# A decoder layer on one core: two stages reordered, a router's ranks shortened, and a block's rows ahead of weights in SyncE's queue

## What was changed

In the state space part, x|B is projected and copied before C, and `b_dot_c` of the next pair comes after the output matmuls. In the experts: PE waits for each half of the low weights by itself; the ranks need two matmuls, and the sums over the sequences before are made on DVE with three shifted additions (`counts`); scores and choice come ahead of stage 0, ranks, places, owners and shares in its middle; the low part of x moves from POOL to DVE and the split of the down weights from POOL to ACT (`round_dn`) and DVE (`rest_dn`); the turn of the next block comes one unit earlier, with its rounding and remainder; the evictions of y come after them. At the end mix and the additions of all tokens but the last two 128s go into the last stage, the last outputs get four banks, and the roots are made in three groups. In SP's queue rows(2) stands before the loop, and in the loop rows(j + 3) ahead of load(j + 4). The diff, cut:

```diff
 def copies(j):
     act.wait_ge(m_g, j * 2)
+    act.wait_ge(m_xp, j + 1)
+    act.wait_ge(m_yd, j * 2)
+    act.activation(bx_t[:, :, :], two(bx[:, :]), ACT.Copy).then_inc(m_x, 1)
     for q in range(2):
         act.wait_ge(m_cp, j * 2 + (q + 1))
         act.activation(c_t[:, 2 * q:2 * q + 2, :], two(bc[:, q, :]), ACT.Copy).then_inc(m_c, 1)
-    act.wait_ge(m_xp, j + 1)
-    act.wait_ge(m_yd, j * 2)
-    act.activation(bx_t[:, :, :], two(bx[:, :]), ACT.Copy).then_inc(m_x, 1)
...
         elif not last:
             project_cbx(j + 1)
-            b_dot_c(j + 1, 0)
...
         mm.then_inc(m_out, 1)
+        if c and not last:
+            b_dot_c(j + 1, 0)
...
     load(3)
+    rows(2)
     for j in range(NBLK):
+        if j + 3 < NBLK:
+            rows(j + 3)
         if j + 4 <= LASTW:
             load(j + 4)
-        if j + 2 < NBLK:
-            rows(j + 2)
         store(j)
...
-    def split_down(w):
...
+    ROOTS = ((0, 4), (4, 6), (6, 8))
...
 def gate_up(q, i):
     if i == 0:
-        pe.wait_ge(w_gl[c], 2 * (w // 2 + 1))
...
     for dst, s in ((gate_of(u), 0), (up_of(u), 1)):
+        if i == 0:
+            pe.wait_ge(w_gl[c], 2 * (w // 2) + s + 1)
...
-    pe.matmul(bx[0][:, 0:BATCH * E], upper[:, :], flat, start=True, stop=False)
-    for d in range(1, BATCH):
-        pe.matmul(bx[0][:, d * E:BATCH * E], ones[:, :], flat[:, 0:(BATCH - d) * E], start=False,
-                  stop=(d == BATCH - 1))
-    for b in range(BATCH):
-        mm = pe.matmul(bx[1][:, 0:E], ones[:, :], sel[:, b, :], start=(b == 0), stop=(b == BATCH - 1))
-    mm.then_inc(r_pf, 1)
+    pe.matmul(bx[0][:, 0:BATCH * E], upper[:, :], flat, start=True, stop=True)
+    pe.matmul(bx[1][:, 0:BATCH * E], ones[:, :], flat, start=True, stop=True).then_inc(r_pf, 1)
...
         gate_up(q, 1)
         if q:
             down(q - 1)
-        gate_up(q, 2)
+        else:
+            ranks()
         if 2 <= q <= NBLK:
             turn_block(q - 1)
+        gate_up(q, 2)
         gate_up(q, 3)
         gate_up(q, 4)
-        if q == 0:
-            ranks()
...
+def round_dn(w):
+    c = w % 2
+    act.wait_ge(e_dn[c], 16 * (w // 2 + 1))
+    if w >= 2:
+        act.wait_ge(f_d, outputs_before(2 if w == 2 else w))
+    act.activation(dn_hi[c][:, :, :], dn_raw[c][:, :, :], ACT.Copy).then_inc(w_dh[c], 1)
...
     round_h(IT * q + 1)
-    if ahead and q != 1:
+    if q == 0:
+        round_dn(0)
+    elif w <= LASTW:
         round_gu(w, 1)
+        round_dn(w)
+    gate(IT * q + 2)
+    if 2 <= q <= NBLK:
+        round_x(q - 1)
     if 3 <= q <= NBLK + 2:
         evict(q - 3, 0)
         evict(q - 3, 1)
-    gate(IT * q + 2)
     gate(IT * q + 3)
     round_h(IT * q + 2)
-    if 2 <= q <= NBLK:
-        round_x(q - 1)
...
+    if q == 0:
+        places()
+        owners()
+        rest_dn(0)
+        shares()
+    elif w <= LASTW:
+        rest_gu(w, 1)
+        rest_dn(w)
...
+    if last:
+        for b in range(2, 6):
+            mix(b)
+        for b in range(4):
+            add_last(b)
+    gated(IT * q + 2)
+    if 2 <= q <= NBLK:
+        rest_x(q - 1)
+    if last:
+        for b in range(4):
+            norm_stats(b)
     gated(IT * q + 3)
     rest_h(IT * q + 2)
+    if last:
+        mix(6)
+        mix(7)
+        norm(0)
...
```

More of the change, by code:

```diff
@@ L1599, in experts @@
         upper = sb("upper_e", [P, P])
+        counts = [sb(f"counts{i}", [P, 4 + BATCH, E]) for i in range(2)]
         ones = sb("ones_e", [P, P])
@@ L1765, in _ @@
                 pool.wait_ge(f_mh, 1)
[L1766 to L1771, removed]
+                for n, (lo, hi) in enumerate(ROOTS):
+                    pool.wait_ge(f_mv, hi)
+                    pool.tensor_scalar(ve[:, lo:hi], mv[:, lo:hi, 1], 1.0, LN_EPS, ALU.mult, ALU.add).then_inc(f_ve, 1)
+                    pool.wait_ge(f_ve, n + 1)
+                    pool.tensor_tensor(rstd[:, lo:hi], ve[:, lo:hi], mh[:, lo:hi], ALU.pow).then_inc(f_r, 1)
             @block.tensor
@@ L1803, in down @@
                         ts = slice(t * P, (t + 1) * P)
-                        if shared(q):
+                        if q == NG_ - 1:
+                            o = last_out(t)
+                            if t < 2:
+                                pe.wait_ge(f_acc, BATCH + 2 * t + 2)
+                            else:
+                                pe.wait_ge(f_xlo, NBLK)
+                        elif shared(q):
                             o = bd[t // 2][:, (t % 2) * DM:(t % 2 + 1) * DM]
@@ L1972, in rest_gu, with rest_dn @@
                                       ALU.subtract).then_inc(w_gl[c], 1)
+                def rest_dn(w):
+                    c = w % 2
+                    dve.wait_ge(w_dh[c], w // 2 + 1)
+                    dve.tensor_tensor(dn_lo[c][:, :, :], dn_raw[c][:, :, :], dn_hi[c][:, :, :].bitcast(F32),
+                                      ALU.subtract).then_inc(w_dl[c], 1)
                 def rest_x(j):
@@ L2031, in places @@
                     dve.wait_ge(r_pf, 1)
-                    step(dve.tensor_tensor(over[:, :, :], bx[1][:, 0:E, None].broadcast_to([P, E, 4]),
+                    dve.wait_ge(r_pad, 2)
+                    per_b = lambda t: t[:, 0:BATCH * E].rearrange("p (b e) -> p b e", e=E)
+                    step(dve.tensor_copy(counts[0][:, 4:, :], per_b(bx[1])))
+                    for n, d in enumerate((1, 2, 4)):
+                        of, to = counts[n % 2], counts[(n + 1) % 2]
+                        step(dve.tensor_tensor(to[:, 4:, :], of[:, 4:, :], of[:, 4 - d:4 + BATCH - d, :], ALU.add))
+                    run = counts[1]
+                    step(dve.tensor_tensor(over[:, :, :], run[:, 4 + BATCH - 1, :, None].broadcast_to([P, E, 4]),
                                            steps_[:, None, :].broadcast_to([P, E, 4]), ALU.is_gt))
@@ L2073, in norm_stats, with norm @@
                     dve.bn_aggr(mv[:, b, :], stats[:, b, :]).then_inc(f_mv, 1)
-                def norm(th):
-                    dve.wait_ge(f_r, th + 1)
-                    for b in range(th * 4, th * 4 + 4):
+                def norm(n):
+                    dve.wait_ge(f_r, n + 1)
+                    for b in range(*ROOTS[n]):
                         dve.tensor_scalar(y[:, b, :], accm[:, b, :], mv[:, b, 0:1], rstd[:, b:b + 1],
@@ L2121, in _ @@
                         owners()
+                        rest_dn(0)
[3 more added lines that the diff above has]
+                        rest_dn(w)
+                    if q in (1, 2):
+                        add(q - 1)
+                    if last:
[9 more added lines that the diff above has]
+                            norm_stats(b)
+                    gated(IT * q + 3)
+                    rest_h(IT * q + 2)
+                    if last:
+                        mix(6)
+                        mix(7)
+                        norm(0)
+                    gated(IT * q + 4)
+                    rest_h(IT * q + 3)
                     if q == 1:
-                        shares()
-                        rest_gu(1, 0)
-                        rest_gu(1, 1)
                         rest_x(0)
                 rest_h(IT * NG_ - 1)
-                for b in range(4):
-                    mix(b)
-                for b in range(4):
-                    norm_stats(b)
-                norm(0)
-                add(NG_ - 1)
-                for b in range(4, BATCH):
-                    mix(b)
-                for b in range(4, BATCH):
-                    norm_stats(b)
-                norm(1)
+                for n in (1, 2):
+                    for b in range(*ROOTS[n]):
+                        add_last(b)
+                    for b in range(*ROOTS[n]):
+                        norm_stats(b)
+                for n in (1, 2):
+                    norm(n)
 def _host_arrays(inputs):
```

97 lines of the change are left out of this document (40 added, 57 removed).

## The program it belongs to

```
x = _layernorm(x + _L0_attn_ref(x, ...))            # state space + MLP
x = _layernorm(x + _L0_xattn_ref(x, ctx_2048, ...)) # cross attention
x = _layernorm(x + _L0_ffn_ref(x, ...))             # experts
```

```
scores = jax.nn.sigmoid(logits)
topk_w, topk_i = jax.lax.top_k(scores, TOPK)
topk_w = topk_w / jnp.sum(topk_w, axis=-1, keepdims=True)
gate = jax.nn.silu(jnp.einsum('th,eih->tei', xt, wg))
up = jnp.einsum('th,eih->tei', xt, wu)
expert_out = jnp.einsum('tei,ehi->teh', gate * up, wd)
out = jnp.einsum('te,teh->th', comb, expert_out)
sgate = jax.nn.silu(jnp.einsum('th,jih->tji', xt, sg))
sup = jnp.einsum('th,jih->tji', xt, su)
out = out + jnp.einsum('tji,jhi->th', sgate * sup, sd)
```

## Where the time went without the edit

| | before |
|---|---|
| median of 3 runs | 876.58 us (873.05 to 876.68) |
| the profiled execution | 870.72 us, span of its instructions 869.0 us |
| granted TensorE clock, mean | 0.954 of 2.4 GHz |
| PE busy | 734.1 us, 84% of the span |
| DVE, ACT, POOL busy | 565.8, 434.9 and 445.1 us |
| experts, PE busy | see the first group of rows below |

### Profiler output for the unedited kernel

How to read it: one execution, slowest core, us unless ns; L and a number is a source line. 1 busy time by engine, 2 the same in 40 slices (tenths; PEclk the granted TensorE clock), 3 DMA queues, 4 the chain that set the end, 5 groups by cost and what they waited for, 6 DMA issues and landing times. The chain is left out here.

```text
span 869.0 us, 15070 instructions
## 1 busy us (share of the span) xinstructions
PE 734.1 (84%) x4958; PEld 651.7 (75%) x4958; DVE 565.8 (65%) x1145; ACT 434.9 (50%) x985; POOL 445.1 (51%) x549
## 2 busy tenths in 40 slices
PE   5998998467999999999999977957889888899963
PEld 4886666356888888888888856937889788888853
DVE  5874677536788878787878845515666666666326
ACT  4443333146777767777767734213545455454310
POOL 0002556467987778777778725351243342434421
PEclk9999999789999999999999997978999999999986
DMA  8006000140100000000000002354464655640211
GB/s 265 1 1 225 1 1 1 45 166 25 56 8 0 6 0 6 1 6 6 0 0 0 2 1 95 113 191 152 159 210 148 218 164 184 203 155 13 69 40 49
DMA packets 45938, 64.80 MB, mean 75 GB/s; under 512 B 4288, under 2 KB 34880, under 8 KB 45632
## 3 DMA queue, kind: packets, MB, share of 16 engines
q1 hardware_dynamic: 43472, 59.79, 20.8%
q0 software_dynamic: 1536, 4.20, 1.5%
q10 hardware_dynamic: 880, 0.17, 0.1%
HBM read 53.14 MB, written 11.01 MB: 74 GB/s over the span
## 5 line engine op out<-in xcount | busy, mean ns | idle before, releaser
L1883 ACT ACTIVATE sg<-bg 128x256 f32<-128x256 f32 (+1 forms) x95 | 40.6, 429 | 177.6 <-PE bg L63 158.9
L61 PE MATMUL bg<-xb_hi,gu_hi 128*128 128x256 f32 x300 | 89.1, 297 | 30.6 <-issue 24.9
L1959 DVE TENSOR_TENSOR hf<-sg,bg 128x256 f32<-128x256 f32 (+1 forms) x95 | 45.0, 474 | 107.6 <-ACT sg L1883 104.7
L1736 POOL TENSOR_SCALAR dn_hi<-dn_raw 128x1280 fp32r<-128x1280 f32 x17 | 39.2, 2303 | 139.6 <-PE bd L63 138.2
L1201 ACT ACTIVATE prob<-b_s,nb,rs 128x256 f32<-128x256 f32 x128 | 70.8, 560 | 37.5 <-DVE nb L1285 37.0
L62 PE MATMUL bg<-xb_lo,gu_hi 128*128 128x256 f32 x300 | 86.9, 290 | 0.0
L63 PE MATMUL bg<-xb_hi,gu_lo 128*128 128x256 f32 x300 | 86.7, 289 | 0.0
L1386 POOL TENSOR_SCALAR prob<-prob,rec 128x256 f32<-128x256 f32 x128 | 82.7, 664 | 6.3 <-DVE rec L1331 6.3
L61 PEld LDWEIGHTS bg<-xb_hi,gu_hi 128*128 128x128 f32 x300 | 59.5, 198 | 33.3 <-issue 27.3
L61 PE MATMUL bd<-dn_hi,eh_hi 128*128 128x256 f32 x230 | 66.9, 291 | 5.1 <-issue 4.9
L63 PE MATMUL bd<-dn_hi,eh_lo 128*128 128x256 f32 x230 | 66.0, 287 | 0.8 <-issue 0.7
(11 more groups left out here) (291 smaller groups left out, 2613.5 us busy)
## 6 DMA issues: line engine op xcount, KB each, us to landing
gu_raw<-in_gu SPq DMA_DIRECT2D x17, 1280.0 KB
dn_raw<-in_dn SPq DMA_DIRECT2D x17, 640.0 KB
rows_in<-zero SPq DMA_DIRECT2D x1, 3840.0 KB, 13.9
x_blk<-rows_in SPq DMA_DIRECT2D x15, 256.0 KB, 4.9
rows_out<-y_sb SPq DMA_DIRECT2D x30, 128.0 KB, 1.7
wq_raw<-in_wq SPq DMA_DIRECT2D x1, 2048.0 KB, 7.8
wkv_raw<-in_wkv SPq DMA_DIRECT2D x1, 2048.0 KB, 12.4
wo_raw<-in_wo SPq DMA_DIRECT2D x4, 512.0 KB, 3.9
```

Source lines behind the costliest of these rows:

```text
L61: pe.matmul(out, lh, rh, start=first, stop=False)
L1736: pool.tensor_scalar(dh, dr, 1.0, 0.0, ALU.mult, ALU.add).then_inc(w_dh[c], 1)
L1883: act.activation(sg[:, u % 3, 0:width(u)], gate_of(u), ACT.Silu).then_inc(f_sg, 1)
L1959: dve.tensor_tensor(hf[:, u % 3, 0:width(u)], sg[:, u % 3, 0:width(u)], up_of(u), ALU.mult).then_inc(f_h, 1)
```

## Measured

Run time went down by 5.8%.

The changed kernel took **823.59 us** (median of 4 runs, 822.68 to 824.79) against 874.82 us of the kernel before (median of 4): a ratio of 0.942, with a 95% interval of 0.938 to 0.946. The forecast was 829.0 us. The profiled execution took 822.68 us, its span 820.9 us; 869.0 - 820.9 = 48.1 us went, where the sum had 47.5.

What follows compares the result with a forecast made beforehand. Blocks were taken as bound by a late xb_lo chain, start and end not by matmul rate; 3.0 + 9.9 + 30.8 + 3.8 = 47.5 us off 870.72 makes 823.2, plus 5.86 to the median: 829 us, range 813 to 845.

Steps and rivals of the forecast that it cites:

- the sum: Whole kernel: gains of 3.0 + 9.9 + 30.8 + 3.8 = 47.5 us off the profiled 870.72 us.
- Part 1: State space: PE's waits for ACT's copies (bx_t) in odd steps go, 3.0 us; bounds 0 and 3.0.
- Part 2a, b, c: Experts' start: one gu_lo half awaited, 1.5 us; shorter ranks, 3.1; DVE's longer list makes PE wait some 4.
- Part 2d: Experts' start: scatter about 9 us earlier, late releases until 2.7 us after it, first block 7.9 us earlier.
- the hold: Start and end: engines released late beside POOL's indirect DMAs; at the start ACT stood idle for 18.66 us.
- no hold: Rival: no late release beside scatter and gather, 7 us more at the start, 9 at the end: 813; chance 0.12.
- Part 3: Thirteen block stages: earlier turn and moved split make a block 11.3 us, 30.8 us less; bounds 18 and 31.5.
- I cost it at nothing: SyncE's queue in the block loop: rows and weights together have 16 us, so the new order costs nothing.
- the weights become late: Rival in the blocks: ACT's round_gu waits for the weights' DMA, 4.1 us late each block: 882; chance 0.04.
- Part 4: End: about 5.5 us less after PE's last matmul, last pause 1.7 longer, net 3.8; bounds -5 and 13.
- Rival 3: End: the gather becomes slower because DVE now works beside it, end 7.5 us later: 836; chance 0.08.
- the 1.24 us: Time of an indirect DMA where DVE works, against 0.96 where it rests; taken as evidence for a slower gather.

Runs made afterwards that it cites:

- the end's order alone: The changed kernel with mix(6), mix(7) and norm(0) moved behind the last remainder on DVE; 824.12 us (0.943).
- the order of stage 0 mended: The changed kernel with gated(2) ahead of places on DVE, rest_dn(0) and shares behind gated(3) and rest_h(2); 822.68 us (0.943).

## Review

### Why the prediction was right, and where it wasn't

- **The sum** came out, 47.5 for 48.1 us of span. The forecast lay 5.4 us too high through the 5.86 us that it added for the gap between the profiled execution and the median: in the changed kernel this gap is 0.9 us, and a fourth run of the kernel before moved its median from 876.58 to 874.82.
- **Part 1** (3.0 us): right. The wait for bx_t went whole and no other took its place.
- **Part 2a, b, c**: right. PE's first wait in the experts fell from 3.53 to 1.93 us (1.6 for 1.5); the scatter began at 543.96, where 546.6 less part 1 was forecast; DVE's longer list made PE wait 3.96 us, where "some 4 us" stood. The 1.93 us is of one execution: with the old queue and with the end's order alone, which share this start, the weights landed later, and the first matmul stood 10.5 and 10.4 us behind the first transposes instead of 9.0.
- **Part 2d, the hold**: right place, wrong form, and some luck in the size. The step said that releases come late until 2.7 us after the scatter. Instead PE itself falters in down(0) from 561 on, first by pauses, then at 0.21 us a matmul instead of 0.12 until 567, and ACT's long wait (7.83 us until 570.68) is for PE's next product. The scatter ended at 567.04, 3 us later than forecast (567 less 3.0): its first DMA took 2.21 us, and four others 1.10 to 1.69 while DVE made gu_lo and dn_lo. But PE's three units began 0.6 us behind it and took 8.2 us, where 10.7 stood, so the first block came at 578.70 instead of 580.5 (583.5 less 3.0; the step's own terms add up to 584.2). That the pauses go with POOL's indirect DMAs, and not with the bytes, the plain scatter and gather show.
- **The Trainium skill's rule** (SBUF — State Buffer, "SBUF: two separate sides") that a DMA can't slow a compute operation spoke for no hold. The plain gather agrees with it as far as it goes: beside 199 GB/s PE was busy for 10.60 of 10.60 us. For POOL's indirect DMAs the rule makes no exception, and beside them down(17) took 16.07 us instead of 7.25: the measurement stays. That SBUF has any part in the pauses is not shown.
- **Part 3** (30.8 us, a block of 11.3): right in size, 31.7 and 11.23; xb_lo is ready half a microsecond early, where 0.65 was the margin. Of its reasons, the turn is worth 0.87 us a block here (12.10 to 11.23), and the other 1.57 us are not taken apart by a run. With the early turn POOL's split gives nothing, 1.48 us in for 1.47 us out on DVE, where the step had it cost 0.3.
- **SyncE's queue, "I cost it at nothing"**: true of the changed kernel, in which no engine waits for rows or weights, but the step missed what the line is for. It was weighed as a risk; it is the condition of the whole of part 3: without it 43 us go, more than the part brought. So the size came out because the line was in the change, not because the step saw what it does. The case without it (rows behind 1.92 MB, in a loop with turn, eviction and store) isn't in the text. The rival "the weights become late" looked at the wrong transfer.
- **Part 4** (3.8 us): the term that failed; 1.4 came. From the start of PE's last matmul to the end it took some 13.8 us and now 7.3, 6.5 less for the forecast 5.5; the last pause grew by 1.6 for 1.7. But the second part of the later gather, in which PE pauses, falls wholly on down(17), which grew from 11.8 to 16.1 us, and down(18) runs 1.1 us longer at a granted clock of 0.70; the gate and up matmuls between the two took some 2 us less. The hold was priced by late releases; what the gather does to PE's own issue wasn't in the sum, though the trace of the kernel before has such pauses.
- Rival 3 is out for the gather: with DVE's mixes beside it each indirect DMA but one still takes 0.94 to 0.99 us. Its sign was weak: the 1.24 us were the first DMA of the burst, and the one at 558.49, beside DVE's hf, took 0.96. In the changed kernel's scatter it shows in small, in the four DMAs of 1.10 to 1.69 us.

### What to carry to other kernels

Before you move a consumer earlier, ask whether its transfer comes early enough: find the transfers that share a queue with it and what stands ahead of them. Here 256 KB landed 7.5 us after their issue behind 1.92 MB of weights, and 2.8 us ahead of them. Test a joined change two by two: here one half alone gave 0, the other 7 us, and both 51. Where a total can't resolve a few microseconds, read the stage and its wait, and say that the total doesn't show it.

### What was not expected of the hardware

- Beside POOL's indirect DMAs PE pauses before single matmuls and weight loads for up to 1.85 us with no releaser, in the second part of a burst of 16 (from 17 us after the first issue in the scatter, 13 in the gather), and stops doing so within 4 us of the burst's last issue. It did so beside every indirect gather, but not beside every scatter: with the order of stage 0 mended PE's records show none there. Plain DMAs of the same bytes, in SyncE's queue and with rows in order, don't do it, and holding the outstanding ones to four doesn't help. What in the indirect DMAs does it stays open.
- With PE never idle in 146 us of block stages, the granted clock is 1.00 throughout, and with pauses of 0.6 us in each block (the late turn) it is 1.00 too. With pauses of about 1.9 us a block it was 0.98 before, and with some 2.6 us a block 0.96 with the old queue.
